# Expert feed-forward on blocks made of two 64-row units instead of one 128-row block

**Profiler page.** One profiled execution on the slowest core, in us unless ns is written; L12 is line 12 of the kernel. 1 busy time (PEld: TensorE's weight loads), 2 busy tenths in 40 slices (PEclk: granted clock), 3 DMA queues, 4 the chain that ended last, 5 costly groups with the idle time before them and its releaser, 6 DMA issues.

```text
span 266.3 us, 8155 instructions
## 1 busy us (share of the span) xinstructions
PE 222.7 (84%) x2880; PEld 198.7 (75%) x2881; DVE 147.9 (56%) x504; ACT 142.0 (53%) x414; POOL 85.5 (32%) x93
## 2 busy tenths in 40 slices
PE   8999899799998998862539999999999999999000
PEld 8877788689876897641519889999999999999000
DVE  7758997667899888887501233333424233332164
ACT  1557587435765776440234665656566666663013
POOL 5000451023473520337400224242423334242422
PEclk9999999899999999975577999999999999999655
DMA  7814643754643336502820222323132323222273
GB/s 238 247 17 154 202 138 98 218 161 118 194 158 122 92 92 179 180 2 89 282 71 0 35 31 47 45 36 56 31 62 31 61 31 52 41 34 30 30 236 118
DMA packets 23528, 27.01 MB, mean 101 GB/s; under 512 B 3191, under 2 KB 19563, under 8 KB 23500
## 3 DMA queue, kind: packets, MB, share of 16 engines
q1 hardware_dynamic: 17638, 21.41, 26.5%
q0 software_dynamic: 4080, 3.97, 9.9%
q10 hardware_dynamic: 1782, 1.25, 1.5%
HBM read 18.95 MB, written 7.68 MB: 100 GB/s over the span
## 4 chain that ended last, share of the span: by engine, by line
PE 71%; DVE 10%; DMA 6%; issue 5%; ACT 3%; POOL 3%; SPq 0%; DVEq 0%; ACTq 0%
PE ps L1040 18%; PE ps L1028 12%; PE ps L1032 7%; PE ps L887 6%; PE ps L917 6%; PE ps L978 4%; PE ps L946 3%; PE ps L892 3%; POOL rows_in L437 3%; PE ps L932 2%; PE ps L965 2%; PE ps L914 2%; DMA sb_qk<-rows_in 2%; PE ps L956 2%; DMA rows_in<-sb_xd,sb_slot_g 2%
## 5 line engine op out<-in xcount | busy, mean ns | idle before, releaser
L456 POOL DMA_INDIRECT acc<-sb_xin,sb_tok_g x23 | 36.3, 1579 | 83.3 <-DVE sb_xin L810 83.3
L559 ACT ACTIVATE sb_big<-ps,sb_b1s 128x128 f32<-128x128 f32 x138 | 38.2, 376 | 27.1 <-PE ps L1032 27.1
L1040 PE MATMUL ps<-sb_w2s,sb_big 128*128 x276 | 50.8, 335 | 0.0
L1040 PEld LDWEIGHTS ps<-sb_w2s,sb_big 128*128 128x128 f32 x276 | 44.2, 190 | 2.8
L1028 PE MATMUL ps<-sb_qk,sb_big 128*128 128x128 f32 x276 | 36.0, 282 | 0.5 <-ACT sb_qk L551 0.5
L1028 PEld LDWEIGHTS ps<-sb_qk,sb_big 128*128 128x128 f32 x276 | 33.9, 198 | 0.9 <-issue 0.9
L805 DVE TENSOR_SCALAR sb_tok_g<-sb_qk,sb_cst 128x1 int32 x23 | 4.9, 214 | 52.8 <-PE ps L1040 52.8
L416 POOL TENSOR_TENSOR sb_rstd<-sb_ve,sb_minus_half 128x2 f32<-128x2 f32 (+1 forms) x16 | 10.4, 650 | 71.2 <-DVE sb_ve L672 71.2
L797 DVE COPY sb_big<-sb_w1s 128x1152 f32 x23 | 18.2, 793 | 25.3 <-issue 12.7
L1032 PE MATMUL ps<-sb_qk,sb_big 64*128 64x128 f32 x276 | 22.2, 295 | 0.0
L628 DVE TENSOR_SCALAR sb_big<-sb_qk,sb_cst 96x256 f32<-96x256 f32 x64 | 19.5, 365 | 4.5 <-ACT sb_qk L491 4.3
(11 more groups left out here) (139 smaller groups left out, 376.3 us busy)
## 6 DMA issues: line engine op xcount, KB each, us to landing
sb_w2s<-w SPq DMA_DIRECT2D x8, 576.0 KB, 3.7
sb_xin<-patches SPq DMA_DIRECT2D x7, 384.0 KB, 4.1
sb_qk<-rows_in SPq DMA_DIRECT2D x23, 104.0 KB, 1.9
sb_w1s<-w SPq DMA_DIRECT2D x8, 288.0 KB, 3.0
sb_w1s<-w SPq DMA_DIRECT2D x24, 96.0 KB, 3.0
acc<-sb_empty SPq DMA_DIRECT2D x1, 1152.0 KB, 6.5
sb_b2s<-b SPq DMA_DIRECT2D x1, 768.0 KB, 4.7
acc<-sb_xr SPq DMA_DIRECT2D x1, 768.0 KB, 4.0
```

Of the source, the lines that this page charges most:

```text
L456: nc.gpsimd.indirect_dma_start(out=acc, out_offset=bass.IndirectOffsetOnAxis(ap=tok_g[:, b], axis=0), in_=yb[:, b], in_offset=None, comput ...
L559: ins = nc.scalar.activation(hid[:, b, m], up_bank(b, m), ACT.Gelu, bias=b1s[:, bass.ds(e, 1), m:m + 1].rearrange("p o n -> p (o n)"))
L1040: ins = mm(ps[:, 6 + b, 0:D], hid[:, b, m], w2s[:, bass.ds(e, 1), m].rearrange("p o n -> p (o n)"), start=(m == 0), stop=(m == MH - 1))
```

**Starting point.**

| what | value |
|---|---|
| median of 3 runs | 268.54 us |
| the profiled execution's own time | 268.12 us |
| its span | 266.3 us |
| PE busy over the span | 222.7 us (84%) |
| DVE / ACT / POOL busy | 147.9 / 142.0 / 85.5 us |
| window 180 to 200 us: PE / DVE / ACT / POOL busy | 20.00 / 6.97 / 12.77 / 6.38 us, PE clock 1.00 |
| window 130 to 140 us: PE busy, PE clock | 4.68 us, 0.67 |
| window 250 to 266 us: PE / DVE / ACT / POOL busy | 0.00 / 6.75 / 3.42 / 3.67 us |
| transposes of the first block begin | 136.80 us |
| L559 ACT, gelu 128x128, x138 | 376 ns each |
| L551 ACT, 64x128, x46; L549 ACT, 128x128, x23 | 449 ns; 459 ns each |
| L797 DVE, copy of w1, 128x1152, x23 | 793 ns each |
| chain of waits: PE, DVE, DMA, issue, ACT, POOL | 71, 10, 6, 5, 3, 3% |

**Computes.**

```python
t = h2.reshape(-1, d)                        # 1024 x 192
logits = t @ gate_w.T + gate_b               # 8 experts
top_val, top_idx = jax.lax.top_k(logits, 2)
score = jax.nn.softmax(top_val, axis=-1)
cw = jnp.zeros((T, E), t.dtype).at[jnp.arange(T)[:, None], top_idx].add(score)
for e in range(E):
    he = jax.nn.gelu(t @ w1[e].T + b1[e], approximate=False)   # 192 -> 768
    ye = he @ w2[e].T + b2[e]                                  # 768 -> 192
    out = out + cw[:, e:e + 1] * ye
```

**Modification.** Each expert's rows are padded to units of 64 instead of 128, at most 39 units; a block of 128 rows now holds two units, each with an expert of its own, and the loop runs over 20 blocks. Both units of a block have their `w1` staged (one by VectorE, one by ScalarE), and the second unit's `w2` is staged too (half by each engine). The products by `w1` are cut to 64 output features by 64 rows, those by `w2` to 64 rows. Blocks go in pairs on TensorE: long products of the first, short products of the first, short products of the second, long products of the second, then transposes of the next pair and two downs. The up bias is added by VectorE from PSUM, and ScalarE's gelu is one instruction a block over 768 elements. A token's two rows are written separately with one share and one token number each, the second by GpSimd, so that a row is 194 elements and not 208. Share and token number are copied out early, after which the row buffer is given back.

```diff
-RW = D + 2 * E
+RW = D + 2
+UR = 64
 XB = 4
-BLOCKS = (2 * T + E * (P - 1)) // P
+UNITS = (2 * T + E * (UR - 1)) // UR
+BLOCKS = (UNITS + 1) // 2
...
-        w1c = big[:, 0:2 * WU].rearrange("p (b n) -> p b n", b=2)
-        hid = big[:, 2 * NC_ * HID:3 * NC_ * HID].rearrange("p (b m q) -> p b m q", b=2, m=MH)
+        share = sb("share", [P, XB, 1])
+        w1c = big[:, 0:4 * WU].rearrange("p (b u n) -> p b u n", b=2, u=2)
+        o = 4 * WU
+        yb = big[:, o:o + XB * D].rearrange("p (b d) -> p b d", b=XB)
+        hid = xin
+        w2c = big2[:, 0:2 * MH * D].rearrange("p (b m d) -> p b m d", b=2, m=MH)
...
+
+        def w2_part(k):
+            return slice(k * MH // 2, (k + 1) * MH // 2)
+
+        def unit_part(u):
+            return slice(u * UR, (u + 1) * UR)
...
             def load_rows(i, b):
-                first = sp.value_load(tab_row[0:1, bass.ds(i, 1)], min_val=0, max_val=E * RS)
-                sp.dma_start(xg[:, b], rows_in[bass.ds(first, P)]).then_inc(s_xg[b], 16)
+                for u in range(2):
+                    first = sp.value_load(tab_row[0:1, bass.ds(2 * i + u, 1)], min_val=0, max_val=E * RS)
+                    sp.dma_start(xg[unit_part(u), b], rows_in[bass.ds(first, UR)]).then_inc(s_xg[b], 16)
...
                 for b in range(XB):
-                    sp.wait_ge(s_y, XB * j + (b + 1 - XB))
+                    sp.wait_ge(s_rows, XB * j + (b + 1 - XB))
                     load_rows(XB * j + b, b)
...
                 u = t % TG
                 pool.wait_ge(S["rstd"], nth("proj1", t))
                 nc.gpsimd.tensor_tensor(xr[:, t], rs[:, u], hs[:, u], ALU.add).then_inc(s_xr, 1)
+                if t >= TG:
+                    pool.wait_ge(*scattered(pair_of(t - TG)))
+                steps.done(nc.gpsimd.tensor_scalar(xd[:, u, 1, 0:D], rs[:, u], mv[:, u, 0:1], rstd[:, u, 0:1],
+                                                   ALU.subtract, ALU.mult))
...
                     nc.gpsimd.indirect_dma_start(
                         out=rows_in, out_offset=bass.IndirectOffsetOnAxis(ap=slot_g[:, u, k:k + 1], axis=0),
-                        in_=xd[:, u], in_offset=None).then_inc(scattered(pair_of(t))[0], 16)
...
-            def gelu(i, b):
-                e = act.value_load(tab_e[0:1, bass.ds(i, 1)], min_val=0, max_val=E - 1)
-                act.wait_ge(s_up, i + 1)
-                for m in range(MH):
-                    ins = nc.scalar.activation(hid[:, b, m], up_bank(b, m), ACT.Gelu,
-                                               bias=b1s[:, bass.ds(e, 1), m:m + 1].rearrange("p o n -> p (o n)"))
-                ins.then_inc(s_hid, 1)
+            def stage_second(i, b):
+                e = act.value_load(tab_e[0:1, bass.ds(2 * i + 1, 1)], min_val=0, max_val=E - 1)
+                nc.scalar.activation(w1c[:, b, 1], w1s[:, bass.ds(e, 1)].rearrange("p o n -> p (o n)"), ACT.Copy
+                                     ).then_inc(s_w1c[1], 1)
+
+            def stage_w2(i, b, downs=None):
+                e = act.value_load(tab_e[0:1, bass.ds(2 * i + 1, 1)], min_val=0, max_val=E - 1)
+                if downs is not None:
+                    act.wait_ge(s_down, downs)
+                nc.scalar.activation(w2c[:, b, w2_part(1)], w2s[:, bass.ds(e, 1), w2_part(1)].rearrange("p o m d -> p (o m) d"),
+                                     ACT.Copy).then_inc(s_w2c[1], 1)
+
+            def gelu(i, hb):
+                act.wait_ge(s_sum, i + 1)
+                nc.scalar.activation(hid[:, hb], hid[:, hb], ACT.Gelu).then_inc(s_hid, 1)
 
             nc.scalar.activation(warm_act[:], minus_half[:, 0:1], ACT.Gelu)
             act.wait_ge(s_tab, 1)
             act.wait_ge(s_wmoe, 16 * N_WMOE)
-            act.wait_ge(s_b1s, 1)
-            turn(0, 0)
-            turn(1, 1)
-            with act.Fori(0, (BLOCKS - 3) // 2) as j:
+            def pair_of_blocks(i, hb, first=False, last=False):
                 for k in range(2):
-                    gelu(2 * j + k, k)
-                    turn(2 * j + (k + 2), k)
-            for i in range((BLOCKS - 3) // 2 * 2, BLOCKS - 1):
-                gelu(i, i % 2)
-                if i + 2 < BLOCKS:
-                    turn(i + 2, i % 2)
-            gelu(BLOCKS - 1, 0)
+                    gelu(i + k, hb + k)
+                    if not last:
+                        stage_second(i + (k + 2), k)
+                        turn(i + (k + 2), k)
+                stage_w2(i + 1, 1, None if first else i)
+                if not last:
+                    stage_w2(i + 2, 0, i + 1)
+
+            for k in range(2):
+                stage_second(k, k)
+            stage_w2(0, 0)
+            for k in range(2):
+                turn(k, k)
+            pair_of_blocks(0, 0, first=True)
+            pair_of_blocks(2, 2)
+            with act.Fori(1, BLOCKS // XB - 1) as j:
+                for p in range(2):
+                    pair_of_blocks(XB * j + 2 * p, 2 * p)
+            pair_of_blocks(BLOCKS - XB, 0)
+            pair_of_blocks(BLOCKS - 2, 2, last=True)
             for b in range(XB):
                 act.wait_ge(s_add[b], added_in(b))
             for u in range(LQ):
...
                 s.done(nc.vector.tensor_scalar(den[:, tt], exd[:, tt], 1.0, None, ALU.add))
+                s.done(nc.vector.tensor_scalar(xd[:, tt, 0, D + 1:RW].bitcast(I32), toks[:, tt].unsqueeze(2), 0.0, None, ALU.add))
+                s.done(nc.vector.tensor_scalar(xd[:, tt, 1, D + 1:RW].bitcast(I32), toks[:, tt].unsqueeze(2), float(T), None,
+                                               ALU.add))
                 s.join()
-                s.done(nc.vector.reciprocal(w01[:, tt, 0:1], den[:, tt]))
+                s.done(nc.vector.reciprocal(xd[:, tt, 0, D:D + 1], den[:, tt]))
                 s.join()
-                s.done(nc.vector.tensor_tensor(w01[:, tt, 1:2], w01[:, tt, 0:1], exd[:, tt], ALU.mult))
-                s.done(nc.vector.scalar_tensor_tensor(out=xd[:, tt, D + E:RW].bitcast(I32), in0=hot[:, tt, 1], scalar=float(T),
-                                                      in1=toks[:, tt].unsqueeze(2).broadcast_to([P, 2, E]),
-                                                      op0=ALU.mult, op1=ALU.add))
-                s.join()
-                s.done(nc.vector.tensor_tensor(hw[:, tt], hot[:, tt], w01[:, tt].unsqueeze(3).broadcast_to([P, 2, 2, E]),
-                                               ALU.mult))
+                s.done(nc.vector.tensor_tensor(xd[:, tt, 1, D:D + 1], xd[:, tt, 0, D:D + 1], exd[:, tt], ALU.mult))
...
-            def expert(i):
-                return dve.value_load(tab_e[0:1, bass.ds(i, 1)], min_val=0, max_val=E - 1)
-
-            def stage_w1(i, b):
-                e = expert(i)
-                nc.vector.tensor_copy(w1c[:, b], w1s[:, bass.ds(e, 1)].rearrange("p o n -> p (o n)")).then_inc(s_w1c, 1)
-
-            def take_y(i, b, xb, k, added=None):
-
-                e = expert(i)
+            def expert(unit):
+                return dve.value_load(tab_e[0:1, bass.ds(unit, 1)], min_val=0, max_val=E - 1)
+
+            def stage_first(b, e):
+                nc.vector.tensor_copy(w1c[:, b, 0], w1s[:, bass.ds(e, 1)].rearrange("p o n -> p (o n)")).then_inc(s_w1c[0], 1)
+
+            def add_bias(i, b, hb, es):
+                dve.wait_ge(s_up, i + 1)
+                for u, e in enumerate(es):
+                    sums = ps[:, 2 + 2 * b:4 + 2 * b, 0:MH // 2 * P].rearrange("p r (m q) -> p m r q", q=P)[:, :, :, unit_part(u)]
+                    to = hid[:, hb, :, unit_part(u)].rearrange("p (m r) q -> p m r q", r=2)
+                    bias = b1s[:, bass.ds(e, 1)].rearrange("p o (m r) -> p (o m) r", r=2)
+                    ins = nc.vector.tensor_tensor(to, sums, bias.unsqueeze(3).broadcast_to([P, MH // 2, 2, UR]), ALU.add)
+                ins.then_inc(s_sum, 1)
+
+            def take_tokens(xb, added=None):
+
                 if added is not None:
                     dve.wait_ge(s_add[xb], added)
+                nc.vector.tensor_scalar(tok_g[:, xb], xg[:, xb, D + 1:RW].bitcast(I32),
+                                        cst[:, C_TOK + TG + xb:C_TOK + TG + xb + 1], None, ALU.min)
+                nc.vector.tensor_copy(share[:, xb], xg[:, xb, D:D + 1]).then_inc(s_rows, 1)
+
+            def take_y(i, b, xb, es, k):
+
                 dve.wait_ge(s_down, i + 1)
-                nc.vector.tensor_scalar(tok_g[:, xb], xg[:, xb, bass.ds(e + (D + E), 1)].bitcast(I32),
-                                        cst[:, C_TOK + TG + xb:C_TOK + TG + xb + 1], None, ALU.min)
-                nc.vector.tensor_tensor(yb[:, xb], ps[:, 6 + b, 0:D], b2s[:, bass.ds(e, 1)].rearrange("p o n -> p (o n)"),
-                                        ALU.add).then_inc(s_y_biased, 1)
+                for u, e in enumerate(es):
+                    rows = unit_part(u)
+                    ins = nc.vector.tensor_tensor(yb[rows, xb], ps[rows, 6 + b, 0:D],
```

(228 more changed lines are left out.)

17 lines of the change are left out of this document (9 added, 8 removed).

**Estimate beforehand.** The prediction took TensorE, never idle for long, to bound the expert stage: 20 blocks at 5.35 us make 107 us, 2 us more than 23 blocks before, so from 268.5 us it forecast 270 us, range 259 to 281.

**Outcome.** Slower: a run takes 3.7% more time than it did.

The changed kernel takes 277.83 us (median, 276.68 to 278.87), the kernel before beside it 268.45 us: 1.0369 times as long, 95% interval 1.0321 to 1.0418, or 9.4 us more. The profiled execution has a span of 276.3 us against 266.3.

What follows compares the result with a forecast made beforehand.

Steps and rivals of the forecast that it cites:

- register loads on ScalarE: Expert stage, ScalarE: register loads added without a size to its growth from 3.0 to about 3.7 us a block.
- The gain from fewer blocks: Expert stage, TensorE: 20 blocks instead of 23 save 3 x 4.57 = 13.7 us at an unchanged price per block.
- the price of small passes: Expert stage, TensorE: 84 more passes a block add 5 to 10 ns each; a block costs 5.35 us.
- the streaming: TensorE's products: streaming stays the same when cut, because pieces in different parts of the array run side by side.
- its own rule: TensorE's products: unchanged streaming plus 5 to 10 ns of overhead on each additional pass.
- the other side: Small passes cost only streaming and loading, 4.7 us a block; kernel ends at about 258 us; faster given 0.41.
- freed row buffers remove no wait: Row loads: freeing rows earlier gains nothing, since row loads end no wait in the steady stretch.
- priced about right: ScalarE: gelu 0.75 us, copies about 1.0 and 0.6, turns 1.4; about 3.7 us a block, under TensorE.
- half a microsecond: Before the sends: GpSimd's extra normalisation may add this much.
- The tail was unchanged: End of the kernel: the tail stays as it was before the change.

**Why the prediction was right in direction and missed the cause.**

The prediction gave 270 us with a range of 259 to 281 and slower as somewhat likelier. The time, 277.8, lies in the range and is slower, but by 9.4 us instead of 1.5, and for another reason than the one named. That it lies in the range is luck: the prediction charged TensorE 13.2 us too much (20 blocks at 5.35 us where 4.69 were measured), and this stood in for the 13.7 us that register loads on VectorE cost, of which it knew nothing.

**The main cause: register loads in a row on VectorE's queue.** VectorE needs the number of each unit's expert in a register before it can add the bias, copy weights or take the result. The changed kernel loads nine numbers at the start of each turn of its loop over four blocks, 0.71 us each, 6.4 us in all, before the first bias addition, and nine more behind the loop. Gelu waits for that addition, the turned rows of the next blocks stand behind gelu in ScalarE's order, and TensorE waits for the rows: at 200 to 220 us it idles 4.2 of 20 us. With the same loads moved to their first use the kernel took 264.1 us instead of 277.8, and it took 264.1 us as well with VectorE's loads left out (its units all taken as expert 0). Four more loads at that place made it 285.9 us, 8.1 more, where 3 turns x 4 x 0.71 us = 8.5. Not all of the wait reached the result: VectorE waited 25.2 us for its queue ahead of these additions, and the kernel lost 13.7 us by it. The prediction had no term for VectorE at all. It spoke of register loads on ScalarE only, in passing. The profile before had a hint of the price: in it the copy of `w1` on VectorE, with one load right ahead of it, waited 12.7 us for its own queue over 23 blocks, 0.55 us apiece. The changed kernel's code had the count, nine `expert(...)` ahead of the first `add_bias`.

**The gain from fewer blocks** was named and sized right: 13.7 us predicted for three blocks. Two blocks fewer in the kernel before gave 9.6 us (7.4 to 11.9) in the time and 8.7 us in the trace, 4.4 to 4.8 each.

**The step that failed: the price of small passes.** The prediction took the streaming as unchanged and added 5 to 10 ns for each of 84 more passes, which put a block at 5.35 us (1.7 long, 1.35 short, 2.1 down, 0.2 transposes) and let this eat the whole gain. Once little held TensorE back a block took 4.69 us: 1.58 long, 0.78 short, 2.03 down, 0.3 transposes. Against the 4.57 us before the change that is 0.12 us for the 84 passes, 1.4 ns each. Most of the error, 0.57 of 0.66 us, lies in the short products. The prediction had 28 ns a pass for them, more than its own rule gives (0.87 us before, plus 36 x 5 to 10 ns, is 1.05 to 1.23 us and not 1.35), and they took 16 ns, in all less than the 0.87 us before. Their 64x64 pieces fill four quarters of the array. The Trainium skill, in "TensorEngine Tiling (Array Packing)", Key Properties, says that different tiles can load weights and multiply in parallel; the trace agrees, since 96 pieces with their loads took 1.56 us, 16 ns each, where 64 columns in one piece at a time would take some 60 ns (an estimate: half of the 119 ns of a pass with 128 columns). The same section says that a change of the tiling mode drains the engine; no run here measures that, and the products follow one another without a visible gap. So the other side that the prediction priced, 4.7 us a block and 258 us, was right about TensorE's total, though 27 ns long and 20 short were each off (32 and 16 measured) and made up for each other. The kernel with loads at use, 264.1 us, came within 6 us of it, and with one load of rows per block as well, 261.9 us, within 4.

**The start, not foreseen.** The prediction said that freed row buffers remove no wait, which held: past the first blocks no wait for rows stands in either (the kernel before has one of 0.7 us among them). It overlooked that two loads of 64 rows per block, each with a register load, double the issue in the row before the first products. The first long product began 3.25 us later. With one load of 128 rows per block (the second unit's own rows left out) the gap between the first two blocks' rows fell from 2.57 to 1.03 us and the kernel took 275.4 us, and 261.9 us with the register loads at use as well. The times, 2.5 and 2.2 us less, have intervals that overlap with those of the kernels compared, but the traces settle it: from the landing of the last rows sent to the first long product it took 7.7 to 7.9 us in the four kernels with two loads per block and 5.1 to 5.2 us in the four with one. So the loads cost 2.7 of the 3.25 us; the rest is when the sends landed, which differs between executions (133.5 to 135.3 us).

**ScalarE** was priced about right: gelu over 768 elements 0.84 us (0.75 predicted), the copies 1.15 and 0.63 (1.0 and 0.6); with loads at use it was busy 15.4 of 20 us, the 3.7 us a block that were predicted, and rarely held TensorE up. GpSimd's last send began 0.2 us later (129.41 and 129.64), not half a microsecond, and in the other kernels with its extra normalisation between 128.1 and 130.3 us, so that no cost of it shows. The tail was unchanged, as said: 19.4 us.

**The sum.** In the span, +3.25 us at the start and +6.7 us in the stage make the 10.0. In the kernel with the loads at use the stage takes 100.1 us, 7.8 us less than before the change; the loads' order then costs 114.6 - 100.1 = 14.5 us. The 100.1 us are some 6 us more than 20 x 4.69 = 93.8. About 2.6 us of it lie in the first pair of blocks, where the clock granted to TensorE was 0.74 from 140 to 150 us and the first long products took 2.83 us instead of 1.55; 1.9 us lie in the pair that starts at 171.94 us, the rest in shorter waits. Part of these 6 us are three waits inside the short products, 2.0 us in all, in which TensorE waited for nothing that the profile shows; their cause stays open.

**What to carry to other kernels.**

A load of a table entry into a register is an instruction of its engine's queue. Count them in the diff, multiply by the time that the trace shows for one, and look where they stand: a row of nine ahead of the first instruction that others wait for held VectorE up for their whole time (25.2 us at four such places) and cost the kernel 13.7 us, each load added to such a row cost nearly its whole time, and the same loads each at its first use cost nothing measurable. When work is moved from one engine to another, give each engine on the new path (here TensorE, VectorE, ScalarE) a sum of its own in the prediction, queue time included, since busy time doesn't count it: VectorE was busy 9.4 of 20 us (200 to 220 us) when its queue set the pace.

**What the runs showed of the hardware.**

- A register load from a table in SBUF takes 0.71 us on VectorE's queue with an index computed from the loop's counter, and 0.6 us with a fixed one behind the loop (starts at 238.03, 238.63 and 239.25 us). On the sync queue a load with its DMA issue comes every 1.23 to 1.34 us at the start of the stage (issues at 135.34, 136.68, 137.93 and 139.16 us).
- VectorE's queue runs ahead of the engine: a load began at 163.57 us while the copy issued before it (163.35, 0.45 us) was still under way. That agrees with the Trainium skill, "Perfetto Trace Analysis", DVE / Act Engine Instruction, by which the sequencer goes on to the next instruction once it has pushed one into the wait queue. This can hide a load placed between vector instructions only in part: with the loads at use VectorE still waited 8.4 us for its queue in the stage (2.3, 4.2 and 1.9 us at three lines), but TensorE did not wait for it.
- 64x64 float32 pieces over four quarters of the array, with 64 columns, cost 16 ns a pass with their weight loads, 128x64 pieces over two halves 32 ns, where before the change a 128x128 pass with 128 columns cost 119 ns (12 passes in 1.43 us). "TensorEngine Tiling (Array Packing)" in the Trainium skill, Instruction Overhead, gives each matmul an overhead of some 60 cycles; an estimate from that figure is 25 ns at the full clock of 2.4 GHz, more than the 16 ns, so by it the overheads of pieces in different quarters would have to overlap. No run here measures the overhead by itself.
